# Sixteen small attention heads: values by fours, all maxima first, 128-row stacks, one filler product per maximum

## Chip, cores and metric

One core of one Trainium2 chip runs the whole program. The metric is the device time of one execution in microseconds. A loop inside the program works through 32 batches of 256 tokens with 128 features, two batches at a time.

## What is computed

Two transformer layers with adaptive normalisation stand one behind the other. Layer 0 has an attention of 8 heads (called A here) and then a block of two local-attention layers with rotary embedding (B0 and B1, each with a gated feed-forward part). Layer 1 has the attention that matters here (called C), and then a feed-forward part with 4-bit rounding (D). C has sixteen heads of eight features, without a mask:

```
q = (x @ W_q.T).reshape(B, L, 16, 8)   # L = 256; k and v likewise
q = _apply_rope(q, sin, cos); k = _apply_rope(k, sin, cos)
scores = jnp.einsum('blhd,bshd->bhls', q, k) / math.sqrt(8)
weights = jax.nn.softmax(scores, axis=-1)
out = jnp.einsum('bhls,bshd->blhd', weights, v).reshape(B, L, 128)
return out @ W_o.T
```

## The kernel before

**Two lanes.** Batches run in two lanes (0 and 1), each with its own buffers and four PSUM banks. A lane's work is a fixed list of steps: A, B0, B1, C, D, and while D of one batch runs, the first steps of the lane's next batch are mixed in. Lane 1 is behind lane 0, so that one lane's C lies beside other stages of the other lane: lane 0's C beside lane 1's B1, lane 1's C beside lane 0's D and its next A.

**The order is written out by hand.** Each of five queues (SP, PE, ACT, DVE, POOL) takes its steps in the order of a list `TURNS`: run lengths that say how many steps of lane 0, then of lane 1, then of lane 0 and so on. Within a queue nothing overtakes; between queues semaphores count. A bank is handed on by pairs of `filled` and `taken` counters; `bank_uses` says which bank each product goes to.

**Stage C before.** q and k are each split into three bf16 parts (`C.split`, on POOL for q and on DVE for k), bounced through HBM by six DMAs and read back by four, so that each head has a stack of 72 rows (nine products of parts, eight features each) in `k_heads`. Three more rows at the top carry the negated maximum: on the q side its three bf16 parts, on the k side ones (`c_rows`, loaded by the SP queue at the head of `C.stack`, line 661). `c_steps` gives the order of the core:

- `max n` (PE line 792, DVE line 1213): two products of 75 rows give the scores of one head, 256 by 256, in one bank; DVE takes the maximum of each row. Banks 0 and 1 take turns.
- `rows g`: DVE splits eight heads' negated maxima into bf16 parts (lines 1222 to 1228), PE turns them into rows (line 800), ACT copies them, SP puts them into the stack (line 685).
- `weights n` (PE line 809, ACT line 1062): two products of 75 rows give the scores transposed and with the maximum taken off; ACT takes the exponential into a buffer. Four buffers take turns.
- `values n` (PE line 823): for two heads, four float32 products of 32 columns by 256 in two column tiles of TensorE (`tile_position=(0, rows)`), accumulated in bank 3 (`C.O`). A float32 product shows as two records in the profile: 32 of these products are 64 records in each C.

The order is: maxima 0 to 7, rows 0, maxima 8 to 11, then weights 0 to 15, with maxima 12 to 15 between weights 0 to 3 (all four of these weights go to bank 2), rows 1 behind the last maximum, and values 0 to 7 by pairs of heads.

Other lines that the prediction speaks of: A, B0 and B1 take their softmax by pairs of heads: `scores` (PE lines 839 and 844), maximum (DVE lines 1236, 1237), exponential (ACT line 1048), `turn` (PE line 856), `values` (PE lines 886 and 869). The plain float32 products of 256 columns are at line 899, D's gate and up products at line 892, the result of B1's feed-forward part at DVE line 1389.

Of the kernel before, what the change touches and what calls it, by code (L numbers as in the profile page):

```python
# [13 lines left out]
P = 128  # L14
# [10 lines left out]
CPAIRS = CHEADS // 2  # L25
CROWS = 3
CSTACK = CROWS + 9 * CDH
CSLOT = 16
C_BESIDE = 12
# [32 lines left out]
def c_steps():  # L62


    steps = [("max", n) for n in range(CGROUP)] + [("rows", 0)] + [("max", n) for n in range(CGROUP, C_BESIDE)]
    for k in range(CHEADS):
        steps.append(("weights", k))
        if C_BESIDE + k < CHEADS:
            steps.append(("max", C_BESIDE + k))
        if C_BESIDE + k == CHEADS - 1:  # L70
            steps.append(("rows", 1))
        if k >= 3 and k % 2:
            steps.append(("values", k // 2 - 1))
    return steps + [("values", CPAIRS - 1)]


def bank_uses():
# [15 lines left out]
    def core_c():  # L93
        for part, n in c_steps():
            if part == "max":
                uses.append((f"CS{n}", n % 2))
            elif part == "rows":
                uses.append((f"CN{n}", 2 - 2 * n))
            elif part == "weights":
                uses.append((f"CT{n}", 2 if n < CHEADS - C_BESIDE else n % 3))  # L100
        uses.append(("C.O", 3))
# [69 lines left out]
BEFORE_C = (out_phases("B1") + geglu_phases(1) + [("x_of_B",)] + norm_phases(4)  # L171
# [71 lines left out]
def in_turns(turns, steps):  # L243

    at = [0, 0]
    for n, run in enumerate(turns.split()):
        L = n % LANES
        for i, step in steps[L][at[L]:at[L] + int(run)]:
# [9 lines left out]
        "start": (  # L258
            "0 1 1 1 1 1 1 1 2 1 2 1 2 1 4 3 1 3 2 1 2 1 2 1 2 1 4 1 5 2 1 1 1 2 1 2 3 1 1 2 3 1 2 1 17 1 1 2 6 1 "
            "2"  # L260
        ),
        "loop": "60 66 6 25 24 2 44 4 15 6 2 9 6 46 48 47",
        "end": (
# [7 lines left out]
        "start": "0 1 1 1 2 1 1 4 1 2 2 1 1 3 1 3 9 3 3 1 3 1 1 2 3 2 4 1 1 1 1 1 1 1 3 2 11 1 9 1 9 1 2",  # L271
        "loop": (
# [5 lines left out]
        ),  # L278
        "end": (
# [7 lines left out]
        "start": "2 4 1 1 2 1 1 1 1 2 1 1 2 2 1 2 1 1 6 4 4 1 3 1 1 2 3 2 3 1 4 3 5 1 4 1 8 1 9 1 5 1 2",  # L287
        "loop": (
# [4 lines left out]
        ),  # L293
        "end": (
# [7 lines left out]
        "start": "0 1 2 2 2 5 1 2 3 2 3 1 6 1 2 1 1 1 1 1 1 4 1 1 2 1 1 1 2 1 5 1 1 2 1 1 4 1 2 1 15 1 2 1 9 1 2",  # L302
        "loop": (
# [4 lines left out]
        ),  # L308
        "end": (
# [7 lines left out]
        "start": "2 1 3 1 2 1 3 2 4 1 1 2 1 4 2 2 3 2 3 1 2 1 1 2 1 1 2 4 3 1 5 1 2 1 5 2 7 1 5 1 10 1 1 1 1",  # L317
        "loop": (
            "6 11 1 1 4 4 1 2 2 1 1 3 4 3 9 4 3 2 3 3 23 23 3 10 25 2 16 3 12 1 11 30 35 1 3 26 3 27 3 16 10 4 1 "
            "4 2 10 1 4 3 1 4 2 5 1 3 2 3 2 3 1 2 1"  # L320
        ),
        "end": (
# [15 lines left out]
def build(nc, ctx, a, out, n_batch):  # L338
# [163 lines left out]
    def weights_c(L, at):  # L502

        return (probsT if at % 4 < 2 else probs)[L][:, at % 2, :]
# [137 lines left out]
    def _(sp):  # L642
# [6 lines left out]
        def phase_step(L, i, phase, *args):  # L649
# [6 lines left out]
            elif phase == "C.stack":  # L656
                sp.wait_ge(s_ksplit[L], 5 * i + 1)
                n, = args
                if n == 0:
                    sp.wait_ge(s_ksplit[L], 5 * i + 1)  # L660
                    sp.dma_start(k_heads[L][0:CROWS].rearrange("p a n -> p (a n)"), a["c_rows"]).then_inc(
                        s_stack[0][L], 16)
# [98 lines left out]
    def _(pe):  # L761
# [20 lines left out]
        def core_step(L, i, core, part, n):  # L782
# [29 lines left out]
            else:  # L812
# [4 lines left out]
                for at in (2 * n, 2 * n + 1):  # L817
                    pe.wait_ge(*is_taken(L, i, f"CT{at}"))
# [743 lines left out]
```

## Time and profile before

| | us |
|---|---|
| median of 3 runs | 4685.1 (4674.24 to 4686.61) |
| the profiled execution | 4683.94 |
| its span, first to last instruction | 4682.1 |
| one pass of the loop (first `max` product of lane 0 at 556.6, then at 843.6) | 287.0 |
| PE busy, DVE busy, ACT busy, POOL busy | 3766.3 (80%), 2934.0 (63%), 2448.2 (52%), 834.8 (18%) |
| mean granted TensorE clock | 0.890 of full |

In every view PE is TensorE's products, PEld its weight loads, DVE the vector engine, ACT the scalar engine, POOL the third one, SP the queue that issues DMAs. A line number is that of the kernel before. "x8" is a count of records. Brackets at the end of a row give the idle time of the engine just before it and what ended it. The granted clock is a share of 2.4 GHz; 0.50 is 1.2 GHz.

### The profile page before, as it was taken

The page shows a single profiled execution, that of the slowest core. Times are in us where ns is not written, and L with a number is a line of the kernel's source. Part 1 is how long each engine was busy: PE and PEld are TensorE (multiplying, and loading weights), DVE is VectorE, ACT ScalarE, POOL GpSimd, SP SyncE. Part 2 cuts the span into 40 slices and gives each one's busy share as a digit, 9 for nine tenths or more (in the row PEclk, how much of TensorE's full clock was granted, in tenths as well). Part 3 has the DMA queues.
Part 4 walks back from the last instruction along what each step waited for, and adds up shares of the span by engine and source line. Part 5 has one row for each costly group of instructions (what it writes and reads, how often), then busy time and mean ns, then how long its engine had stood idle before and what let it go on. Part 6 is the DMA issues. An engine that isn't in the chain of part 4 may idle for free. (4 is left out here: it accounts for less than half of the span.)

```text
span 4682.1 us, 82305 instructions
## 1 busy us (share of the span) xinstructions
PE 3766.3 (80%) x20833; PEld 2213.4 (47%) x20833; DVE 2934.0 (63%) x8376; ACT 2448.2 (52%) x7044; POOL 834.8 (18%) x968
## 2 busy tenths in 40 slices
PE   4788888888878878888787888888788887887876
PEld 3444444445444444444454454454444444444543
DVE  3666666565665666666656666666666666666665
ACT  2545546455554645546455464555545555464553
POOL 0212212021120211202112021211202112021120
PEclk9889989898898989989899898988989989898987
DMA  2010000101001010000100001000010100001001
GB/s 72 1 44 5 23 25 2 45 4 33 15 5 42 4 43 5 22 24 4 44 5 22 26 2 44 5 23 25 2 45 4 44 5 22 24 4 44 3 14 32
DMA packets 120031, 100.15 MB, mean 21 GB/s; under 512 B 13730, under 2 KB 109324, under 8 KB 119436
## 3 DMA queue, kind: packets, MB, share of 16 engines
q1 hardware_dynamic: 119532, 94.26, 7.0%
q8 instruction: 220, 3.60, 0.3%
q14 instruction: 279, 2.29, 0.2%
HBM read 51.50 MB, written 41.94 MB: 20 GB/s over the span
## 5 line engine op out<-in xcount | busy, mean ns | idle before, releaser
L1048 ACT ACTIVATE probs<-banks,negmax 128x128 f32<-128x128 f32 (+1 forms) x1536 | 626.0, 428 | 334.3 <-DVE negmax L1237 333.0
L1062 ACT ACTIVATE probsT<-banks 128x384 f32<-128x384 f32 (+1 forms) x1056 | 506.5, 526 | 438.3 <-PE banks L856 237.3
L754 POOL TENSOR_TENSOR probsT<-rz,one_col 128x256 f32<-128x256 f32 x384 | 233.8, 614 | 1902.6 <-DVE rz L1243 1902.6
L1236 DVE TENSOR_REDUCE negmax<-banks 128x1 f32<-128x128 f32 x768 | 218.7, 285 | 501.1 <-PE banks L844 496.6
L856 PE MATMUL banks<-ident,probs 128*128 128x128 f32 x2304 | 366.6, 295 | 167.7 <-DVE qk_sin L1247 115.3
L717 POOL TENSOR_TENSOR qk_cos<-qk_cos,qk_sin 128x512 f32<-128x512 f32 x256 | 324.9, 1269 | 933.3 <-DVE qk_sin L1344 933.3
L892 PE MATMUL banks<-wqkv_b,shifted 128*128 128x512 f32 x768 | 409.8, 650 | 64.8 <-DVE shifted L1325 61.8
L1213 DVE TENSOR_REDUCE neg_c<-banks 128x2 f32<-128x512 f32 x512 | 339.1, 684 | 110.1 <-PE banks L792 103.3
L856 PEld LDWEIGHTS banks<-ident,probs 128*128 128x128 f32 x2304 | 267.1, 148 | 279.9 <-issue 177.3
L844 PE MATMUL banks<-kT,qT 64*128 64x128 f32 (+1 forms) x3072 | 380.8, 369 | 0.0
L869 PE MATMUL banks<-probsT,v_ab 128*64 128x256 f32 (+1 forms) x3072 | 360.0, 358 | 0.0
L1048 ACT ACTIVATION_READ_ACCUMULATOR probs<-banks,negmax 128x1 f32 x1536 | 328.2, 214 | 0.0
L1247 DVE TENSOR_TENSOR qk_sin<-banks,hT 128x256 f32<-128x256 f32 x384 | 162.2, 422 | 265.0 <-ACT hT L1062 174.8
L1237 DVE TENSOR_REDUCE negmax<-banks 128x1 f32<-128x256 f32 x768 | 318.5, 415 | 0.0
L792 PE MATMUL banks<-k_heads 75*128 75x256 bf16 x1024 | 253.4, 352 | 79.5 <-DVE neg_c L1213 45.3
L844 PEld LDWEIGHTS banks<-kT,qT 64*128 64x128 f32 x3072 | 214.6, 197 | 132.8 <-issue 132.8
L886 PE MATMUL banks<-ident,probsT 128*128 128x128 f32 x896 | 192.9, 304 | 103.2 <-ACT probsT L1062 57.6
L869 PEld LDWEIGHTS banks<-probsT,v_ab 128*64 128x64 f32 x3072 | 196.7, 143 | 133.5 <-issue 83.0
L1098 ACT ACTIVATE k_heads<-banks 128x512 f32<-128x512 f32 x256 | 152.7, 596 | 195.7 <-PE banks L892 139.4
L1072 ACT ACTIVATE rstd<-mean_var,eps_col 128x2 f32<-128x2 f32 x192 | 56.6, 295 | 376.4 <-DVE mean_var L1273 374.1
L892 PEld LDWEIGHTS banks<-wqkv_b,shifted 128*128 128x128 f32 x768 | 141.8, 203 | 195.4 <-issue 105.2
L839 PE MATMUL banks<-mask_bf,ident_bf 128*128 128x384 bf16 x768 | 201.0, 346 | 20.9 <-ACT kT L1062 16.9
(172 smaller groups left out, 7075.3 us busy)
## 6 DMA issues: line engine op xcount, KB each, us to landing
bounce<-probs SPq DMA_DIRECT2D x192, 192.0 KB, 2.8
k_heads<-bounce SPq DMA_DIRECT2D x128, 288.0 KB
x_in<-in_x SPq DMA_DIRECT2D x32, 128.0 KB, 2.1
out_x<-x_out SPq DMA_DIRECT2D x32, 128.0 KB, 1.9
wqkv_b<-in_wqkv_b SPq DMA_DIRECT2D x1, 1536.0 KB
k_heads<-in_c_rows SPq DMA_DIRECT2D x32, 48.0 KB
k_heads<-neg_rows SPq DMA_DIRECT2D x64, 12.0 KB
wqkv_a<-in_wqkv_a SPq DMA_DIRECT2D x1, 768.0 KB
```

The source lines that it names most:

```text
L717: g.tensor_tensor(qk_cos[L][:, u, :], qk_cos[L][:, u, :], qk_sin[L][:, u % 2, :], ALU.add).then_inc(s_rotsum[L], 1)
L754: g.tensor_tensor(spread_rz(L).rearrange("p t (a d) -> p t a d", d=DH), both, one_col[:].unsqueeze(2).unsqueeze(3).broadcast_to([P, NT, 2, ...
L792: last = mm(ps(L, name)[:, t * T:(t + 1) * T], q[:, h, t * P:(t + 1) * P], k[:, h, :], start=True, stop=True)
L844: last = mm(ps(L, f"S{p}.{a}")[:, cols], qT[L][rows, c, t * P:(t + 1) * P], kT[L][rows, c, 0:(t + 1) * P], start=False, stop=True, tile_po ...
L856: last = tp(ps(L, name)[:, n * P:(n + 1) * P], pair_probs[L][:, 2 * (p % 2) + a, n * P:(n + 1) * P], ident[:])
L869: last = mm(acc[DH * a:DH * (a + 1), s * P:T], v_ab[L][:, s, 2 * c + a, :], probsT[L][:, a, s * T:s * T + T - s * P], start=(s == 0), stop ...
L892: mm(ps(L, name)[:, 0:w.shape[-1]], src[:, t * P:(t + 1) * P], w, start=True, stop=True).then_inc(sem_filled(L, name), 1)
L1048: last = f(pair_probs[L][:, b, cols], ps(L, f"S{p}.{a}")[:, cols], ACT.Exp, bias=negmax[L][:, b, t:t + 1], accum_out=z[L][:, b, t:t + 1])
L1062: f(dst, src, func).then_inc(sem_taken(L, name), 1)
L1213: v.tensor_reduce(neg_c[L][:, C_ORDER[n], :], ps(L, name).rearrange("p (t n) -> p t n", t=NT), AX_X, ALU.max, negate=True).then_inc(sem_ta ...
L1236: v.tensor_reduce(negmax[L][:, b, 0:1], both[:, a, 0:P], AX_X, ALU.max, negate=True)
L1237: v.tensor_reduce(negmax[L][:, b, 1:2], both[:, a, P:3 * P], AX_X, ALU.max, negate=True).then_inc(s_max[L], 1)
```

## The change

- `values n` takes four heads in four column tiles: 16 records in a row, four steps in each C instead of eight. The exponentials get eight buffers instead of four: four slots of `qk_cos` (free in C) join the old ones.
- All sixteen maxima stand ahead of the first exponential. `rows` is cut in two: `neg g` (the split on DVE) stays behind the eighth and the sixteenth maximum, `rows g` (product, copy, DMA) comes two maxima later, and for the second group behind weights 2. The weights take turns through banks 2, 0 and 1 from the first on.
- The stacks have 128 rows: 72 of data, three for the maxima, 53 of zeros on both sides. `c_rows` is now 56 rows (896 KB instead of 48) and its DMA is a step of its own, `C.rows`, directly behind `x_of_B`, when B1's feed-forward part has been taken.
- Ahead of each maximum's two products PE issues one filler: identity by 256 columns of the mask, in bf16, into bank 3, whose result is overwritten by the values.
- The run lengths of all five queues are new.

Cut to its core:

```diff
 def c_steps():
-    steps = [("max", n) for n in range(CGROUP)] + [("rows", 0)] + [("max", n) for n in range(CGROUP, C_BESIDE)]
+    steps = [("max", n) for n in range(CGROUP)] + [("neg", 0), ("max", CGROUP), ("max", CGROUP + 1), ("rows", 0)]
+    steps += [("max", n) for n in range(CGROUP + 2, CHEADS)] + [("neg", 1)]
     for k in range(CHEADS):
         steps.append(("weights", k))
-        if C_BESIDE + k < CHEADS:
-            steps.append(("max", C_BESIDE + k))
-        if C_BESIDE + k == CHEADS - 1:
+        if k == 2:
             steps.append(("rows", 1))
-        if k >= 3 and k % 2:
-            steps.append(("values", k // 2 - 1))
-    return steps + [("values", CPAIRS - 1)]
+        if k >= 5 and k % 4 == 1:
+            steps.append(("values", k // 4 - 1))
+    return steps + [("values", CQUADS - 1)]
...
+            elif phase == "C.rows":
+                sp.wait_ge(*is_taken(L, i, "B1.y"))
+                sp.dma_start(k_heads[L][C_DATA:P].rearrange("p a n -> p (a n)"), a["c_rows"]).then_inc(s_stack[0][L], 16)
...
-            q, k = stacks[L][0:CSTACK, 0], stacks[L][0:CSTACK, 1]
+            q, k = stacks[L][:, 0], stacks[L][:, 1]
...
+                if n == 0:
+                    pe.wait_ge(*is_free(L, i, "C.O"))
+                mm(ps(L, "C.O")[:, 0:C_FILL], ident_bf[:], mask_bf[:, 0, 0:C_FILL], start=True, stop=True)
...
-                for at in (2 * n, 2 * n + 1):
+                four = range(4 * n, 4 * n + 4)
+                for at in four:
                     pe.wait_ge(*is_taken(L, i, f"CT{at}"))
                 for s in range(NT):
-                    for at in (2 * n, 2 * n + 1):
+                    for at in four:
```

In the new order of the PE queue two places can be read off that the prediction uses. Lane 1's `scores 0` and `turn 0` of B0, and the same two of B1, now follow each other with no product of either lane between them; before, lane 0's second v product of B1 stood in the one place and lane 0's `C.qk` in the other. And lane 1's `C.qk`, which stood between lane 0's values 3 and weights 10, now stands behind lane 0's `C.tok`, the first product after its C; lane 1's first maximum, which stood behind lane 0's `tok 5`, stands behind `tok 0` of lane 0's next batch.

## Rows read from the trace of the kernel before

**Rows 1.** The page, part 1: busy time of each engine.
```profile
PE 3766.3 (80%) x20833; PEld 2213.4 (47%) x20833; DVE 2934.0 (63%) x8376; ACT 2448.2 (52%) x7044; POOL 834.8 (18%) x968
```
**Rows 2.** Windows of one pass: from:to, length, busy PE PEld DVE ACT POOL, clock, DMA.
```profile
585.00:595.00 10.00, 9.87 (x72) 5.33 (x70) 4.79 (x8) 5.39 (x10) 3.41 (x5) 1.00 0.36 104
601.00:621.00 20.00, 15.72 (x56) 6.68 (x57) 15.91 (x45) 7.03 (x17) 0.19 (x1) 0.50 0.09 24
625.00:635.00 10.00, 10.00 (x70) 5.74 (x66) 5.60 (x10) 4.87 (x10) 0.00 (x0) 1.00 0.00 0
```
**Rows 3.** Window of the microsecond in which the clock falls.
```profile
597.00:598.00 1.00, 0.52 (x1) 0.50 (x2) 0.00 (x0) 0.34 (x1) 0.00 (x0) 0.63 0.52 61
```
**Rows 4.** Timeline: lane 0's weights, exponentials and values (start, length).
```profile
588.87 1.06 PE L823 MATMUL banks<-probsT,v_c 128*32 128x256 f32 x8
589.86 0.61 PE L809 MATMUL banks<-k_heads 75*128 75x256 bf16 x4
590.29 1.09 ACT L1062 ACTIVATE probsT<-banks 128x512 f32<-128x512 f32 x2 [0.44 <-PE banks L809]
590.40 1.06 PE L823 MATMUL banks<-probs,v_c 128*32 128x256 f32 x8
```
**Rows 5.** Timeline: twelve records of plain float32 products, full clock.
```profile
627.32 2.75 PE L899 MATMUL banks<-hT,wqkv_a 128*128 128x256 f32 x12
```
**Rows 6.** Groups by line and form: busy us, mean ns, idle before.
```profile
L823 PE MATMUL banks<-probsT,v_c 128*32 128x256 f32 x1024 | 137.1, 389 | 4.3 <-issue 1.2
L1213 DVE TENSOR_REDUCE neg_c<-banks 128x2 f32<-128x512 f32 x512 | 339.1, 684 | 110.1 <-PE banks L792 103.3
L792 PE MATMUL banks<-k_heads 75*128 75x256 bf16 x1024 | 253.4, 352 | 79.5 <-DVE neg_c L1213 45.3 <-DMA k_heads<-bounce 31.9
L800 PE MATMUL banks<-ident_bf,neg_parts 128*48 128x128 bf16 x64 | 16.2, 254 | 41.4 <-DVE neg_parts L1228 40.8
```
**Rows 7.** Timeline: maxima's products at full clock (lane 0), at half (lane 1).
```profile
556.64 0.61 PE L792 MATMUL banks<-k_heads 75*128 75x256 bf16 x4
603.38 1.06 PE L792 MATMUL banks<-k_heads 75*128 75x256 bf16 x4
```
**Rows 8.** Timeline: D's gate product at half clock, its up product at full.
```profile
617.66 2.71 PE L892 MATMUL banks<-wg_q,qk_sin 128*128 128x352 f32 x4
621.29 1.35 PE L892 MATMUL banks<-wu_q,qk_sin 128*128 128x352 f32 x4
```
**Rows 9.** Timeline: lane 1's weights 0 and 3, with maxima between.
```profile
613.14 0.63 PE L809 MATMUL banks<-k_heads 75*128 75x256 bf16 x2
...
617.20 0.61 PE L809 MATMUL banks<-k_heads 75*128 75x256 bf16 x2
```
**Rows 10.** Timeline: lane 1 from B1's end to its first maximum; lane 0's `C.tok`.
```profile
579.98 0.48 DVE L1389 SCALAR_TENSOR_TENSOR yT<-banks,b,yT 128x256 f32<-128x256 f32 x1
586.51 1.99 PE L899 MATMUL banks<-hT,w_c 128*128 128x256 f32 x8
590.65 3.52 SPq L667 DMA_DIRECT2D bounce<-probs  x6
594.79 0.65 PE L886 MATMUL banks<-ident,probsT 128*128 128x128 f32 x4
596.34 1.56 SPq L675 DMA_DIRECT2D k_heads<-bounce  x4
601.60 0.61 PE L792 MATMUL banks<-k_heads 75*128 75x256 bf16 x2 [1.57 <-DMA k_heads<-bounce]
```
**Rows 11.** DMA issues by line: count, KB each.
```profile
k_heads<-bounce SPq DMA_DIRECT2D x128, 288.0 KB
k_heads<-in_c_rows SPq DMA_DIRECT2D x32, 48.0 KB
```
**Rows 12.** Timeline: one pair's softmax, from its first maximum to its last exponential.
```profile
500.94 0.29 DVE L1236 TENSOR_REDUCE negmax<-banks 128x1 f32<-128x128 f32 x1 [1.79 <-PE banks L844]
503.11 0.22 ACT L1048 ACTIVATION_READ_ACCUMULATOR probs<-banks,negmax 128x1 f32 x1
```

More of the change, by code:

```diff
@@ L25 @@
 CPAIRS = CHEADS // 2
+CQUADS = CHEADS // 4
+C_FILL = 256
 CROWS = 3
-CSTACK = CROWS + 9 * CDH
+C_DATA = 9 * CDH
+CSTACK = C_DATA + CROWS
 CSLOT = 16
-C_BESIDE = 12
 C_PARTS = [(2, 0, 0), (2, 1, 0), (4, 0, 1), (5, 0, 2), (4, 1, 1), (5, 1, 2)]
@@ L93, in core_c @@
     def core_c():
+        turn = 2
         for part, n in c_steps():
@@ L96, in core_c @@
                 uses.append((f"CS{n}", n % 2))
[L97 to L100, printed above, removed]
+            elif part == "rows" and n == 0:
+                uses.append((f"CN{n}", 2))
+            elif part in ("rows", "weights"):
+                uses.append((f"CN{n}" if part == "rows" else f"CT{n}", turn))
+                turn = (turn + 1) % 3
         uses.append(("C.O", 3))
@@ L170 @@
 BEFORE_B1 = out_phases("B0") + geglu_phases(0) + rotary_phases(1)
-BEFORE_C = (out_phases("B1") + geglu_phases(1) + [("x_of_B",)] + norm_phases(4)
+BEFORE_C = (out_phases("B1") + geglu_phases(1) + [("x_of_B",), ("C.rows",)] + norm_phases(4)
             + [("C.qk",), ("C.v",), ("C.split",)] + [("C.stack", n) for n in range(len(C_PARTS) + CGROUPS)])
@@ L257 @@
     "sync": {
[L258 to L262, printed above, removed]
+        "start": "9 1 2 1 1 1 3 1 2 1 6 1 4 3 1 1 1 3 1 1 3 1 1 1 3 2 2 1 4 1 4 1 3 1 2 1 1 1 1 1 4 1 2 2 1 2 6 4 2",
+        "loop": "51 1 10 2 6 1 13 49 11 16 65 103 40 20 8 12",
         "end": (
[4 rows of a table removed]
[4 rows of a table added]
         ),
@@ L270 @@
     "tensor": {
-        "start": "0 1 1 1 2 1 1 4 1 2 2 1 1 3 1 3 9 3 3 1 3 1 1 2 3 2 4 1 1 1 1 1 1 1 3 2 11 1 9 1 9 1 2",
+        "start": "0 1 1 1 3 3 1 1 2 1 1 1 1 2 2 1 3 2 5 4 2 4 4 1 2 1 1 2 3 1 3 3 4 1 1 1 7 1 3 1 8 1 12",
         "loop": (
[5 rows of a table removed]
[5 rows of a table added]
         ),
         "end": (
[4 rows of a table removed]
[3 rows of a table added]
         ),
@@ L286 @@
     "scalar": {
-        "start": "2 4 1 1 2 1 1 1 1 2 1 1 2 2 1 2 1 1 6 4 4 1 3 1 1 2 3 2 3 1 4 3 5 1 4 1 8 1 9 1 5 1 2",
+        "start": "0 1 1 3 3 1 5 1 1 2 3 3 1 1 4 2 1 1 1 3 1 2 3 1 2 1 1 2 2 1 1 1 3 1 4 2 6 1 2 1 2 1 7 1 5 1 10",
         "loop": (
[4 rows of a table removed]
[4 rows of a table added]
         ),
         "end": (
[4 rows of a table removed]
[4 rows of a table added]
         ),
@@ L301 @@
     "vector": {
-        "start": "0 1 2 2 2 5 1 2 3 2 3 1 6 1 2 1 1 1 1 1 1 4 1 1 2 1 1 1 2 1 5 1 1 2 1 1 4 1 2 1 15 1 2 1 9 1 2",
+        "start": "0 2 2 1 2 1 3 1 1 5 3 1 2 1 1 1 2 3 1 1 9 1 1 5 1 2 3 1 2 1 1 1 1 2 5 1 5 1 9 1 14 1 1",
         "loop": (
[4 rows of a table removed]
[4 rows of a table added]
         ),
         "end": (
[4 rows of a table removed]
[4 rows of a table added]
         ),
@@ L316 @@
     "gpsimd": {
-        "start": "2 1 3 1 2 1 3 2 4 1 1 2 1 4 2 2 3 2 3 1 2 1 1 2 1 1 2 4 3 1 5 1 2 1 5 2 7 1 5 1 10 1 1 1 1",
+        "start": "4 1 4 3 1 2 1 1 1 1 1 2 1 1 1 1 2 1 3 1 2 1 1 1 3 1 1 2 2 1 2 1 1 4 3 3 1 2 1 1 16 1 3 1 4 1 10",
         "loop": (
-            "6 11 1 1 4 4 1 2 2 1 1 3 4 3 9 4 3 2 3 3 23 23 3 10 25 2 16 3 12 1 11 30 35 1 3 26 3 27 3 16 10 4 1 "
-            "4 2 10 1 4 3 1 4 2 5 1 3 2 3 2 3 1 2 1"
+            "0 8 2 3 1 1 2 6 8 2 2 1 12 4 1 3 5 3 3 3 23 17 1 6 57 13 1 3 5 23 35 27 6 5 3 4 9 27 1 1 3 2 13 32 3 "
+            "3 4 3 2 4 2"
         ),
         "end": (
[4 rows of a table removed]
[4 rows of a table added]
         ),
@@ L502, in weights_c @@
     def weights_c(L, at):
+        if at % 8 < 4:
+            return qk_cos[L][:, at % 4, :]
         return (probsT if at % 4 < 2 else probs)[L][:, at % 2, :]
@@ L658, in phase_step @@
                 n, = args
[L659 to L662, printed above, removed]
                 if n < len(C_PARTS):
@@ L674, in phase_step @@
                 for w in range(2):
-                    sp.dma_start(stacks[L][CROWS:CSTACK, w, heads, :], bounce[L][w].rearrange(
+                    sp.dma_start(stacks[L][0:C_DATA, w, heads, :], bounce[L][w].rearrange(
                         "a b (d h) n -> (a b d) h n", h=CHEADS)[:, heads, :]).then_inc(s_stack[g][L], 16)
@@ L684, in core_step @@
                 sp.wait_ge(*is_taken(L, i, f"CN{n}"))
-                sp.dma_start(stacks[L][0:CROWS, 0, CGROUP * n:CGROUP * (n + 1), :], neg_rows[L][:, n, :]).then_inc(
+                sp.dma_start(stacks[L][C_DATA:CSTACK, 0, CGROUP * n:CGROUP * (n + 1), :], neg_rows[L][:, n, :]).then_inc(
                     s_rows[n][L], 16)
@@ L811, in core_step @@
                 last.then_inc(sem_filled(L, name), 1)
-            else:
+            elif part == "values":
                 if n == 0:
                     pe.wait_ge(*is_taken(L, i, "C.v"))
-                    pe.wait_ge(*is_free(L, i, "C.O"))
-                for at in (2 * n, 2 * n + 1):
+                four = range(4 * n, 4 * n + 4)
+                for at in four:
                     pe.wait_ge(*is_taken(L, i, f"CT{at}"))
                 for s in range(NT):
-                    for at in (2 * n, 2 * n + 1):
+                    for at in four:
                         h = C_ORDER[at]
@@ L826, in core_step @@
                                   stop=(slot == 1 and s == NT - 1), tile_position=(0, rows), skip_group_check=True)
-                if n == CPAIRS - 1:
+                if n == CQUADS - 1:
                     last.then_inc(sem_filled(L, "C.O"), 1)
@@ L1214, in core_step @@
                                 ALU.max, negate=True).then_inc(sem_taken(L, name), 1)
-            elif part == "rows":
+            elif part == "neg":
                 neg = neg_c[L][:, CGROUP * n:CGROUP * (n + 1), :].rearrange("p h t -> p (h t)")
@@ L1509, in shape_constants @@
     c["c_rope"] = np.stack([cosc * s, sinc * s, cosc, sinc]).astype(f)
-    ones = np.full((CROWS, CHEADS * T // 2), 0x3F803F80, np.uint32).view(f)
-    c["c_rows"] = np.concatenate([np.zeros_like(ones), ones], 1)
+    rows = np.zeros((P - C_DATA, 2, CHEADS * T // 2), np.uint32)
+    rows[:CROWS, 1] = 0x3F803F80
+    c["c_rows"] = rows.view(f).reshape(P - C_DATA, CHEADS * T)
     return c
```

65 rows, old and new, of the table TURNS are left out of this document.

## The prediction

> **What bounds the kernel now.** I began with the busy times [rows 1]: no engine is full. PE leads with 80%, but its durations are those of pipelined records, so the number says only that PE has the most to do. The second look was at windows of one pass, because C is where the change is. In lane 0's and in lane 1's stretch of exponentials and values PE is busy for 9.87 and 10.00 of 10 us, at full clock, while DVE and ACT stand near half [rows 2]. In these stretches PE sets the pace, and a product less there is time won for both lanes. In lane 1's stretch of maxima, 601 to 621, it is another: PE and DVE are each busy for nearly 16 of 20 us, and the granted clock is 0.50, which is 1.2 GHz [rows 2]. It had fallen at 597 to 598, when PE had one product in a microsecond [rows 3]. The third look was at the timeline of single steps, to price them.
>
> **The sum goes against the profiled execution's 4684 us**, 1 us below the median of the runs. There are 32 stages C (16 in each lane), and I count a pass of the loop 16 times.
>
> **Values by fours.** Two heads' weights and values now take PE from 588.87 to 590.40, 1.53 us: 0.99 from the start of the values to the next weights and 0.54 from those to the next values; ACT needs 1.09 for the same two heads [rows 4]. So PE is the slower of the two, 3.06 us for four heads. How much do column tiles overlap? Twelve plain float32 records take 2.75 us; with the 0.4 us that a lone record lasts, (2.75 - 0.4) / 11 = 0.21 each [rows 5]. The eight records of one values step take 1.06 us in four pairs, (1.06 - 0.39) / 3 = 0.22 for a pair [rows 4, 6]. A second tile is thus free today. With four tiles no row shows anything. At best the third and fourth are free too: sixteen records in the 0.99 us of eight. At worst only two run at a time: 0.99 + 4 x 0.22 = 1.87. I take 1.2, near the lower end, because the second tile cost nothing. Four heads then need 2 x 0.54 + 1.2 = 2.28 us on PE, ACT 2 x 1.09 = 2.18. Saved: 0.78 us, four times in each of 32 stages, **100 us**. The bounds: 113 where ACT sets the pace (3.06 - 2.18 = 0.88), 14 where only two tiles overlap (0.11).
>
> On the third tile the Trainium skill has a number, in "TensorE: Matmul & The Clock Gate", section "Measured speedup vs the span model": three column tiles gave 2.38 times the throughput of one. Carried to four tiles at the same efficiency that is 3.2, a values step of about 1.27 us by my estimate, and a saving of 0.71 x 128 = 91 us. For two tiles the trace shows no such loss (0.22 against 0.21 us), so the row decides, and what four do is for the next trace to show.
>
> **`neg` before `rows`.** PE waited 41.4 us in all ahead of the 64 rows products, for DVE's last part [rows 6]. Two maxima now stand between. They cover the four small DVE steps, but the wait can go over to the second group, which comes in the midst of the weights. I take half, **20 us** saved; bounds 0 and 41.
>
> **Filler products.** 512 of them. At half clock four such records take 1.06 us and two 0.62 [rows 7, 9], so one of 256 bf16 columns costs 0.22 us there; at full clock half of it, 0.11, as D's products show [rows 8]. All on the path, that is 56 us at full and 113 at half clock. But a maximum costs DVE 0.684 us, and PE waited 79.5 us ahead of the maxima's products [rows 6]: in lane 1's stretch, where DVE is busy, the filler falls into that wait. In lane 0's stretch PE has pair steps of lane 1 to do, and a filler is paid: 256 x 0.11 = 28. I take **20 us** lost; bounds 0 and 113. The 53 rows of zeros I price at **0**: a record of 128 rows and 128 columns has a mean of 254 ns, one of 75 rows and 256 columns 352 [rows 6], so length goes with columns and clock, and rows have no price that these show, nor a gain but by the clock.
>
> **The clock.** The fillers should bring it back early in the maxima. What does it cost now? D's gate products, four records, take 2.71 us at half clock, and the up products of the same size 1.35 at full [rows 8]: 1.36 us. The maxima themselves go by DVE's 0.684 us, which no clock changes. I take 1.9 us a pass, **30 us**; bounds 0 and half of the 15.7 us that PE is busy at half clock [rows 2], 126.
>
> **All maxima first.** The four that move ahead take 4 x 0.684 = 2.7 us of DVE. In exchange, weights 0 to 3, which wait for one bank and for maxima between them, come every (617.20 - 613.14) / 3 = 1.35 us [rows 9]; with three banks in turn ACT's 0.55 sets their pace. 4 x 1.35 = 5.4 before, 2.7 + 4 x 0.6 = 5.1 after: **0**. If nothing lay beside the four, 128 x 0.684 = 88 us lost.
>
> **`C.rows`.** 896 KB instead of 48. The read-back of 4 x 288 KB takes from 596.34 until before 601.60, 5.3 us, so these rows would take some 4.1 us [rows 10, 11]. From the end of B1 at 580.5 to the first bounce at 590.65 there are 10 us [rows 10], which cover it: **0**. On SP the step now stands ahead of the load of the next x and waits for B1's result; behind it are only steps of the same lane that come later anyway. Without the cover: 4.1 x 32 = 131.
>
> **The order.** Between a pair's first maximum and its last exponential lie 503.33 - 500.94 = 2.4 us [rows 12]. In two places a pass nothing of PE covers this any more. What stood there, one v product (0.65 us) and `C.qk` (1.99 us [rows 10]), goes into other gaps: **15 us** lost, bounds 0 and 2.64 x 16 = 42. The later `C.qk` of lane 1 is dearer. From its start to lane 1's first maximum are 601.60 - 586.51 = 15.1 us, and it now begins behind lane 0's `C.tok`; from there to the first maximum are 601.60 - 594.79 = 6.8 us today [rows 10]. So lane 1's maxima come up to 15.1 + 0.65 - 6.8 = 8.9 us later as lane 0 counts. Lane 0's steps towards D run undisturbed meanwhile, and get that far ahead. I take 1.3 us a pass, **20 us** lost; bounds 0 and 142.
>
> The sum: -100 - 20 - 30 + 20 + 15 + 20 = -95, and 4684 - 95 is about **4590 us**.
>
> **The rivals.**
>
> *Two tiles at a time, or the exponentials.* If the four tiles overlap no more than two do, or if ACT, which also has the other lane's work, sets the pace of four heads at nearly 3 us, the first term shrinks to 14: 4684 - 14 + 5 = 4675, within 0.3% of no change. For it: nothing in the trace has four tiles, and ACT would be at 2.18 of 2.28 us. Against: ACT is busy for about half of both stretches [rows 2]. The Trainium skill names this way of going in "TensorEngine Tiling (Array Packing)", section "PSUM Bottleneck": after a speedup by tiles the copying out of PSUM may become the bound. By the rows ACT comes within 5% of PE, so the rule would take the rest of the gain but not what I count.
>
> *The waits of the two lanes fall together (slower).* Place: lane 0's way from `C.tok` to `tok 0`, lane 1's split, bounce and read-back. Both have little for PE. Today the bounce lies beside lane 0's exponentials, with PE busy for 9.87 of 10 us [rows 2, 10]; in the new order it doesn't. Price: the whole 8.9 us a pass, 142 us in place of 20. That is 4590 + 122 = 4712. It decides above about 7 us a pass. For it: lane 0's chain has few products and DVE does most. Against: what lane 0 does undisturbed there it needn't do later.
>
> *The clock stays up further.* If the half-clock stretch goes altogether and its PE time is on the path, 126 instead of 30: 4494. Against: DVE is as busy as PE there.
>
> **How the numbers follow.** The forecast has 0.57, between 4520 and 4650; the two-tile or ACT case 0.16, half of it still faster by a little; the case of the lanes 0.17, of which 0.04 would leave the time where it is; the clock 0.10. A measurement of this kernel can tell about 0.3%, 14 us, from no change. So: faster 0.57 + 0.10 + 0.08 = 0.75; same 0.08 + 0.04 = 0.12; slower 0.13. The range goes from the clock case at 4500 to 4695: it leaves out the slower case and the far end of the clock's. The likeliest case's own range is 4520 to 4650.
>
> **What would show it.** Right: values steps of sixteen records in about 1.2 us, four a stage; PE's idle time ahead of the rows product under half of 41 us; a granted clock of 1 within lane 1's maxima; a pass near 281 us. Wrong: values steps near 1.9 us; a clock of 0.50 through the maxima in spite of the fillers; a stretch of several microseconds between lane 0's `C.tok` and lane 1's first maximum with PE nearly idle; waits on the DMA of `C.rows`.

## Result and profile after

The changed kernel takes 4571.07 us (median of 4 runs, 4562.78 to 4573.26), the kernel before 4684.08 beside it: a ratio of 0.9753, 95% interval 0.9741 to 0.9764. That is 113 us less, inside the likeliest case's own range (4520 to 4650) and 19 us below the forecast. The profiled execution is one of 4562.78 us, with a span of 4561.0 us and a mean granted clock of 0.929 (before 0.890).

Busy times, from the page of the kernel after, against [rows 1]:

```profile
PE 3557.5 (78%) x21345; PEld 2181.8 (48%) x21345; DVE 2932.6 (64%) x8376; ACT 2432.7 (53%) x7044; POOL 843.9 (19%) x968
```

PE has 512 products more, the fillers, and is busy for 209 us less; the others stand where they stood.

Groups of the kernel after by line and form (826 are the values, 812 the weights, 792 the fillers, 795 the maxima's products, 803 the rows products, 1216 the maximum on DVE), against [rows 6]:

```profile
L1216 DVE TENSOR_REDUCE neg_c<-banks 128x2 f32<-128x512 f32 x512 | 327.4, 685 | 45.2 <-PE banks L795 41.1
...
L795 PE MATMUL banks<-k_heads 128*128 128x256 bf16 x1024 | 219.7, 306 | 24.3 <-DVE neg_c L1216 17.1
...
L812 PE MATMUL banks<-k_heads 128*128 128x256 bf16 x1024 | 161.4, 274 | 3.2 <-DMA k_heads<-neg_rows 1.4 <-ACT qk_cos L1065 0.5 <-ACT probs L1065 0.2
...
L792 PE MATMUL banks<-mask_bf,ident_bf 128*128 128x256 bf16 x512 | 157.9, 308 | 23.7 <-DMA k_heads<-bounce 23.7
...
L826 PE MATMUL banks<-qk_cos,v_c 128*32 128x256 f32 x1024 | 68.5, 385 | 3.1 <-ACT qk_cos L1065 1.1
...
L826 PE MATMUL banks<-probsT,v_c 128*32 128x256 f32 x512 | 67.7, 385 | 12.5 <-ACT probs L1065 12.5
...
L803 PE MATMUL banks<-ident_bf,neg_parts 128*48 128x128 bf16 x64 | 15.2, 238 | 9.5 <-ACT qk_cos L1065 5.8 <-DVE neg_parts L1231 3.7
```

Two readings. PE's wait ahead of the rows products is 9.5 us where it was 41.4. And PE now has a wait that it hardly had: 12.5 us ahead of the values, for the exponentials (`ACT probs`); before, the groups of the values had 4.3 and 1.2 us of idle time in all. This wait comes with the new order and not with the fours: with pairs in the same order it is 11.1 us (`e5_pairs_new_order`, below).

Timeline of the kernel after, one pass of lane 0's C and lane 1's way to its first maximum (start, length), against [rows 4, 10]:

```profile
558.83 0.28 PE L792 MATMUL banks<-mask_bf,ident_bf 128*128 128x256 bf16 x1
...
576.91 1.07 PE L826 MATMUL banks<-qk_cos,v_c 128*32 128x256 f32 x16
...
577.91 0.61 PE L812 MATMUL banks<-k_heads 128*128 128x256 bf16 x4
...
588.38 0.41 PE L826 MATMUL banks<-probsT,v_c 128*32 128x256 f32 x2 [0.74 <-ACT probs L1065]
...
590.56 0.60 PE L889 MATMUL banks<-ident,probsT 128*128 128x128 f32 x4
...
591.45 1.99 PE L902 MATMUL banks<-hT,w_c 128*128 128x256 f32 x8 [0.30 <-ACT hT L1088]
...
595.94 3.25 SPq L667 DMA_DIRECT2D bounce<-probs  x6
...
601.61 1.56 SPq L675 DMA_DIRECT2D k_heads<-bounce  x4
...
606.85 0.39 PE L792 MATMUL banks<-mask_bf,ident_bf 128*128 128x256 bf16 x1 [0.43 <-DMA k_heads<-bounce]
...
835.43 0.28 PE L792 MATMUL banks<-mask_bf,ident_bf 128*128 128x256 bf16 x1
```

Sixteen records of four column tiles last 1.07 us, and the next weights start 1.00 us behind the values: eight records of two tiles lasted 1.06 and gave way after 0.99 [rows 4]. The third and the fourth tile are free here. From its first maximum to its `C.tok`, lane 0 takes 590.56 - 558.83 = 31.7 us; before, from 556.64 [rows 7] to 594.79 [rows 10], 38.2. From there to lane 1's first maximum it is the other way round: 606.85 - 590.56 = 16.3 us, against 6.8 [rows 10]. The pass, from one first maximum of lane 0 to the next, takes 835.43 - 558.83 = 276.6 us in place of 287. Passes differ: leaving out the last, they take 281.7 to 287.0 us in the kernel before and 274.0 to 280.4 in the kernel after, whose very first maximum stands some 9 us later; so 16 times this difference is more than the 113 us gained.

Windows of the kernel after (from:to, length, busy PE PEld DVE ACT POOL, clock, DMA): lane 0's exponentials and values, the stretch before lane 1's maxima, and then 20 us from lane 1's first maximum:

```profile
576.00:590.00 14.00, 12.38 (x113) 6.99 (x110) 6.09 (x26) 12.57 (x26) 0.00 (x0) 1.00 0.23 52
591.00:606.00 15.00, 6.26 (x27) 3.96 (x26) 9.19 (x28) 1.77 (x5) 3.54 (x6) 0.75 0.50 134
...
606.85:616.85 10.00, 8.99 (x44) 4.99 (x45) 9.31 (x26) 4.71 (x9) 0.00 (x0) 0.74 0.12 35
616.85:626.85 10.00, 9.92 (x70) 6.83 (x69) 9.80 (x21) 4.69 (x10) 0.00 (x0) 1.00 0.02 5
```

The same 20 us in the kernel before, from its lane 1's first maximum:

```profile
601.60:611.60 10.00, 7.15 (x27) 2.80 (x28) 8.56 (x23) 1.17 (x4) 0.19 (x1) 0.50 0.11 32
611.60:621.60 10.00, 9.17 (x33) 4.37 (x33) 7.77 (x24) 6.08 (x11) 0.00 (x0) 0.52 0.01 3
```

The clock comes back within lane 1's maxima: 0.74 and then 1.00, where it stayed near 0.50. Lane 0's maxima had lost clock too, which the prediction didn't look at. The 20 us from lane 0's first maximum, in the kernel before and in the kernel after:

```profile
556.64:576.64 20.00, 16.86 (x86) 9.65 (x85) 14.93 (x39) 9.68 (x24) 0.61 (x1) 0.83 0.01 1
...
558.83:578.83 20.00, 17.93 (x137) 10.84 (x136) 16.47 (x47) 9.93 (x33) 1.23 (x2) 1.00 0.05 14
```

In lane 0's exponentials ACT is now as busy as PE, where it stood at half [rows 2]. And in the 15 us after lane 0's `C.tok` PE is busy for 6.26: the bare stretch that the slower rival foresaw is there, and the kernel is faster all the same.

Of the DMAs, the load of the next x, which now stands behind the 896 KB, lands 7.0 us (median) after its issue, where it landed after 2.1.

### The profile page after: what moved, and what is told of

Read it like the earlier page. It is cut to its first block and busy times, and to the rows that moved or that the text cites. A ratio compares the mean times of both kernels' runs of the same rounds, so it can differ in the third digit from the quotient of the medians.

```text
span 4561.0 us, 83325 instructions
## 1 busy us (share of the span) xinstructions
PE 3557.5 (78%) x21345; PEld 2181.8 (48%) x21345; DVE 2932.6 (64%) x8376; ACT 2432.7 (53%) x7044; POOL 843.9 (19%) x968
## 5 line engine op out<-in xcount | busy, mean ns | idle before, releaser
L1065 ACT ACTIVATE probsT<-banks 128x384 f32<-128x384 f32 (+1 forms) x928 | 436.1, 521 | 244.7 <-PE banks L859 219.4
L895 PE MATMUL banks<-wqkv_b,shifted 128*128 128x512 f32 x768 | 394.7, 634 | 129.5 <-DVE shifted L1328 80.3
L859 PEld LDWEIGHTS banks<-ident,probs 128*128 128x128 f32 x2304 | 256.9, 145 | 287.1 <-issue 165.2
L1216 DVE TENSOR_REDUCE neg_c<-banks 128x2 f32<-128x512 f32 x512 | 327.4, 685 | 45.2 <-PE banks L795 41.1
L872 PE MATMUL banks<-probsT,v_ab 128*64 128x256 f32 (+1 forms) x3072 | 337.5, 341 | 0.0
L795 PE MATMUL banks<-k_heads 128*128 128x256 bf16 x1024 | 219.7, 306 | 24.3 <-DVE neg_c L1216 17.1
L889 PE MATMUL banks<-ident,qk_cos 128*128 128x128 f32 x1024 | 180.6, 336 | 48.1 <-POOL qk_cos L727 35.9
```

The lines of the kernel that those rows point to most:

```text
L795: last = mm(ps(L, name)[:, t * T:(t + 1) * T], q[:, h, t * P:(t + 1) * P], k[:, h, :], start=True, stop=True)
L859: last = tp(ps(L, name)[:, n * P:(n + 1) * P], pair_probs[L][:, 2 * (p % 2) + a, n * P:(n + 1) * P], ident[:])
L872: last = mm(acc[DH * a:DH * (a + 1), s * P:T], v_ab[L][:, s, 2 * c + a, :], probsT[L][:, a, s * T:s * T + T - s * P], start=(s == 0), stop ...
L895: mm(ps(L, name)[:, 0:w.shape[-1]], src[:, t * P:(t + 1) * P], w, start=True, stop=True).then_inc(sem_filled(L, name), 1)
L1065: f(dst, src, func).then_inc(sem_taken(L, name), 1)
L1216: v.tensor_reduce(neg_c[L][:, C_ORDER[n], :], ps(L, name).rearrange("p (t n) -> p t n", t=NT), AX_X, ALU.max, negate=True).then_inc(sem_ta ...
```

## Experiments

The total fits the forecast, but the sum could be right for the wrong reasons. So its terms were taken out one at a time: from the changed kernel, and as parts put alone into the kernel before. All medians below stand against the kernel before run beside them (4687.54, 4689.33 and 4686.53 us in three groups); a ratio is known to about 0.2%, some 9 us.

### Fillers and rows of zeros, out of the new kernel

`e1_no_filler` leaves out the filler:

```diff
-                mm(ps(L, "C.O")[:, 0:C_FILL], ident_bf[:], mask_bf[:, 0, 0:C_FILL], start=True, stop=True)
```

> The changed kernel without the sixteen filler products of each C. My sum has 30 us won by the clock and 20 us paid for the fillers: without them the time goes from 4571 to about 4581, the granted clock falls from 0.93 towards 0.90, and it stays at 0.50 through lane 1's maxima. If the fillers are only a cost: about 4550, with the clock as it is. If the clock is where most of the gain came from: 4620 or more.

`e3_rows75` keeps the filler, and the products read the 75 rows with data; the 896 KB are still loaded:

```diff
-            q, k = stacks[L][:, 0], stacks[L][:, 1]
+            q, k = stacks[L][0:CSTACK, 0], stacks[L][0:CSTACK, 1]
```

> The changed kernel with products over 75 rows of the stacks instead of 128 (the DMA of the 56 rows stays). My sum priced the rows at 0: 4571 within 14 us, clock 0.93. If the rows of zeros help to keep the clock up: the clock falls and the time rises to 4581 or more.

`e4_rows75_no_filler` has both edits.

> Both taken away: products over 75 rows and no fillers. If only the fillers act, as in the run without them (4581 by my sum). If rows and fillers both act on the clock, later than either alone.

| kernel | median us | ratio, 95% | mean clock |
|---|---|---|---|
| after | 4571.07 | 0.9753 (0.9741 to 0.9764) | 0.929 |
| `e1_no_filler` | 4593.62 | 0.9802 (0.9783 to 0.9821) | 0.911 |
| `e3_rows75` | 4618.45 | 0.9850 (0.9832 to 0.9868) | 0.910 |
| `e4_rows75_no_filler` | 4650.18 | 0.9926 (0.9905 to 0.9946) | 0.896 |

The fillers are worth 23 us with 128 rows and 32 with 75. The rows of zeros, which I had priced at nothing, are worth 47 us with fillers and 57 without; both together 79. Where time goes shows in the windows of 20 us from lane 1's first maximum. In `e3_rows75`:

```profile
609.12:619.12 10.00, 9.36 (x34) 4.98 (x35) 7.76 (x22) 3.54 (x9) 0.00 (x0) 0.50 0.12 34
619.12:629.12 10.00, 9.91 (x62) 6.95 (x60) 9.45 (x20) 4.37 (x9) 0.00 (x0) 0.92 0.01 2
```

In `e1_no_filler`:

```profile
609.58:619.58 10.00, 8.78 (x27) 3.41 (x27) 8.34 (x24) 4.03 (x9) 0.00 (x0) 0.50 0.12 32
619.58:629.58 10.00, 9.90 (x63) 6.59 (x63) 9.59 (x21) 4.82 (x10) 0.00 (x0) 0.91 0.01 3
```

In `e4_rows75_no_filler`:

```profile
613.33:623.33 10.00, 8.79 (x27) 3.41 (x27) 8.33 (x24) 4.03 (x9) 0.00 (x0) 0.50 0.11 31
623.33:633.33 10.00, 9.90 (x45) 6.78 (x46) 8.46 (x19) 3.74 (x8) 0.00 (x0) 0.76 0.01 2
```

With one of the two gone the first ten microseconds run at 0.50 throughout, and in the next ten the clock is back early (0.91, 0.92); with both gone it is 0.76 there. Of these four only the kernel with both has 0.74 and then 1.00. DVE, which takes the maxima, gets more done by it: it is busy for 19.1 of the 20 us in the kernel after and for 17.2 in `e3_rows75`, 1.9 us of the 3 that the 47 us make in a pass. For lane 0's maxima in this pass one of the two is enough: the 20 us from the first run at 1.00 in `e1_no_filler` and in `e3_rows75`, and at 0.74 in `e4_rows75_no_filler`:

```profile
562.64:582.64 20.00, 17.91 (x96) 10.35 (x97) 15.08 (x38) 6.51 (x21) 1.22 (x2) 0.74 0.05 13
```

That the rows act by the clock and not by the length of a product shows in the weights of `e3_rows75`, which run mostly at full clock:

```profile
L812 PE MATMUL banks<-k_heads 75*128 75x256 bf16 x1024 | 163.3, 276 | 3.7 <-DMA k_heads<-neg_rows 2.2 <-ACT qk_cos L1065 0.5 <-ACT probs L1065 0.2
```

276 ns with 75 rows, 274 with 128.

### More fillers

`e12_more_fillers` fills lane 1's and lane 0's wait for the stacks too, with 8 fillers at `C.split` and 3 at each of the eight `C.stack` steps:

```diff
+            elif phase in ("C.split", "C.stack"):
+                if phase == "C.split":
+                    pe.wait_ge(*is_free(L, i, "C.O"))
+                for _ in range(8 if phase == "C.split" else 3):
+                    mm(ps(L, "C.O")[:, 0:C_FILL], ident_bf[:], mask_bf[:, 0, 0:C_FILL], start=True, stop=True)
```

> The changed kernel with more fillers: eight at each lane's split step and three at each of its eight stack steps, where PE has little else. If the clock is what the stretch between C.tok and the first maximum still loses (0.50 from 598.7 to 612.1): 20 to 40 us less, 4530 to 4550, clock 0.95. If the fillers stand in the way of lane 0's chain there, 32 of them at 0.11 to 0.22 us a lane: 4571 to 4650.

4614.80 us, ratio 0.985 (0.9833 to 0.9866): 44 us more than the new kernel, at a mean clock of 0.940. The group of the added fillers:

```profile
L988 PE MATMUL banks<-mask_bf,ident_bf 128*128 128x256 bf16 x1024 | 164.1, 314 | 0.0
```

PE is busy with them for 164 us, and on balance they cost more than the higher clock gives back. Which lane's fillers stand in whose way was not tried apart.

### Values: how much do the tiles overlap, and what is it worth?

`e2_two_tiles` was to let only two column tiles run at a time, by the order of the records in a step:

```diff
-                for s in range(NT):
-                    for at in four:
+                for two, s in ((0, 0), (0, 1), (2, 0), (2, 1)):
+                    for at in four[two:two + 2]:
```

> The changed kernel with the sixteen records of a values step taken as two heads and then two heads, so that only two column tiles can overlap; order of the steps as changed. My sum: a values step goes from 1.07 us to about 1.95, 0.78 us of it on the path of four heads, so 4571 + 100 = about 4670. If ACT has set the pace in this stage by now, or the gain came from the new order: below 4610.

4568.04 us, ratio 0.9748 (0.9731 to 0.9766): the new kernel's time. Its timeline tells why:

```profile
577.00 1.09 PE L826 MATMUL banks<-qk_cos,v_c 128*32 128x256 f32 x16
...
588.51 0.41 PE L826 MATMUL banks<-probsT,v_c 128*32 128x256 f32 x2 [0.74 <-ACT probs L1065]
588.54 0.41 PE L826 MATMUL banks<-probs,v_c 128*32 128x256 f32 x2
588.75 0.39 PE L826 MATMUL banks<-probsT,v_c 128*32 128x256 f32 x2
```

The sixteen records still take 1.09 us. The edit didn't undo what it was meant to: records of the second pair of tiles ran beside those of the first although they stood behind them. In the last step, where the pairs read different buffers, the second pair (`probs`) starts at 588.54, 0.03 us after the first (`probsT`) and ahead of six of the first pair's eight records, which come from 588.75 on. That nothing overtakes within a queue is thus true of the kernel's steps as they are written, but not of one step's products in different tiles. So the values were put back to pairs outright, one pair behind each second weights step, on PE alone (`e5_pairs_new_order`), and in the other direction the kernel before was given fours at every second values step, with eight buffers (`e6_fours_old_order`):

```diff
-            elif part == "values":
+            if part == "weights" and n >= 3 and n % 2 or (part, n) == ("values", CQUADS - 1):
+                n = n // 2 - 1 if part == "weights" else CPAIRS - 1
...
-                four = range(4 * n, 4 * n + 4)
+                two = (2 * n, 2 * n + 1)
```

> The changed kernel with the values by pairs again: each pair's eight records stand behind the next odd weights, as in the kernel before, in the new order of all queues. The run before this one showed that the order of sixteen records in one step does not keep the four tiles apart, so this one sets other products between the pairs. My sum (fours are worth 100 us): 4670. If the clock has most of the gain and ACT or DVE the pace here: 4610 or less.

```diff
+        if at % 8 < 4:
+            return qk_cos[L][:, at % 4, :]
...
-                for at in (2 * n, 2 * n + 1):
+                if n % 2 == 0:
+                    return
+                four = range(2 * n - 2, 2 * n + 2)
+                for at in four:
```

> The kernel before with the values by fours alone: every second values step takes four heads, eight buffers, everything else and the order of all queues as before. My sum: 4684 - 100 = about 4585. If the whole of the change but rows and fillers is worth 37 us, as the run with neither says (4687 to 4650): 4650 or more.

`e5_pairs_new_order` takes 4688.08 us, ratio 0.9999 (0.9988 to 1.001): without the fours the whole gain is gone, and they are worth 117 us in the new order, whose run lengths came with them. `e6_fours_old_order` takes 4631.29, ratio 0.988 (0.9865 to 0.9895): in the old order they are worth 58. What takes their place there is in the groups of `e6_fours_old_order` (828 values, 811 weights, 794 the maxima's products):

```profile
L794 PE MATMUL banks<-k_heads 75*128 75x256 bf16 x1024 | 253.4, 351 | 88.0 <-DVE neg_c L1218 45.1 <-DMA k_heads<-bounce 40.2
...
L811 PE MATMUL banks<-k_heads 75*128 75x256 bf16 x1024 | 194.4, 302 | 23.2 <-DMA k_heads<-neg_rows 9.2 <-ACT qk_cos L1067 8.9 <-ACT probs L1067 3.8
...
L828 PE MATMUL banks<-qk_cos,v_c 128*32 128x256 f32 x1024 | 70.3, 393 | 3.8 <-issue 2.3
...
L828 PE MATMUL banks<-probsT,v_c 128*32 128x256 f32 x512 | 68.5, 389 | 17.0 <-ACT probs L1067 17.0
```

and, for the same places, in two groups of the kernel before:

```profile
L809 PE MATMUL banks<-k_heads 75*128 75x256 bf16 x1024 | 194.0, 301 | 6.4 <-ACT probsT L1062 3.9 <-ACT probs L1062 0.9 <-DMA k_heads<-neg_rows 0.2
...
L823 PE MATMUL banks<-probs,v_c 128*32 128x256 f32 x1024 | 136.7, 388 | 1.2 <-ACT probs L1062 1.2
```

and of the values of `e5_pairs_new_order`:

```profile
L826 PE MATMUL banks<-probs,v_c 128*32 128x256 f32 x512 | 67.7, 385 | 11.1 <-ACT probs L1065 11.1
```

Ahead of weights and values PE waits 44 us in all in `e6_fours_old_order` (29.7 of them for exponentials, 9.2 for the DMA of the rows) and 12 in the kernel before (with the 4.3 of [rows 6]); in the new order it waits 19 with fours (3.2 + 3.1 + 12.5) and 12 with pairs (0.3 + 0.5 + 11.1). So fours bring 32 us of waiting in the old order and 7 in the new. Ahead of the maxima the wait for the stacks grows by 8 in the old order (40.2 against 31.9 [rows 6]) and stays where it was in the new (23.7 against 23.2). Where PE's idle time counts in full, these are 25 and 8 of the 59 us that separate 58 from 117; what the rest is was not settled.

### The other half alone, and the parts together in the old order

`e7_fill_old_order` is the kernel before with 128 rows and fillers, values by pairs:

```diff
+                sp.wait_ge(*is_taken(L, i, "B1.y"))
+                sp.dma_start(k_heads[L][C_DATA:P].rearrange("p a n -> p (a n)"), a["c_rows"]).then_inc(s_stack[0][L], 16)
...
-            q, k = stacks[L][0:CSTACK, 0], stacks[L][0:CSTACK, 1]
+            q, k = stacks[L][:, 0], stacks[L][:, 1]
...
+                mm(ps(L, "C.O")[:, 0:C_FILL], ident_bf[:], mask_bf[:, 0, 0:C_FILL], start=True, stop=True)
```

(The 896 KB are loaded at SP's `C.qk` step.) `e9_fours_fill_old_order` has this edit and that of `e6_fours_old_order`: everything but the order. `e8_all_but_order` also moves rows product 0, its copy and its DMA two maxima later, within the old order:

```diff
-            elif part == "rows":
+            if (part, n) == ("rows", 0):
+                return
+            if (part, n) in (("max", CGROUP + 1), ("rows", 1)):
+                n = 0 if part == "max" else 1
```

> The kernel before with 128-row stacks and one filler per maximum, order and values as before (the DMA of the rows stands at the step that loads the next x). In the new order rows and fillers together were worth 79 us. If they act by the clock in lane 1's maxima alone, whatever the order: about 4610, clock near 0.92, and 1.0 within lane 1's maxima. If it is the new order that lets them act: 4670 or more.

> The kernel before with fours, 128-row stacks and fillers, the rows product where it was, order of the queues as before. Alone, fours gave 58 us and rows with fillers 41 in this order. If they add up: 4689 - 99 = 4590, 10 us ahead of the run that also moved the rows product (there PE waited 43 us for the DMA of the rows ahead of the first weights). If moving the rows product helped there after all: 4610 or more.

> The kernel before with fours, 128-row stacks, fillers, and the rows product of the first group two maxima later; twelve maxima ahead and four between the first weights, order of the queues as before. If the parts add up and the new order with all maxima first is worth nothing or costs (my 35 us): 4571 or below, to 4540. If the new order has a part in the gain: 4590 or more.

| kernel | median us | ratio, 95% | mean clock |
|---|---|---|---|
| `e6_fours_old_order` | 4631.29 | 0.9880 (0.9865 to 0.9895) | 0.890 |
| `e7_fill_old_order` | 4647.94 | 0.9906 (0.9891 to 0.9921) | 0.920 |
| `e9_fours_fill_old_order` | 4589.85 | 0.9787 (0.9771 to 0.9803) | 0.919 |
| `e8_all_but_order` | 4600.56 | 0.9810 (0.9788 to 0.9832) | 0.913 |

In the old order the two halves add up: 58 + 41 = 99, and together they give 97. The new order with both is worth 19 more (4589.85 to 4571.07). Moving the rows product alone is no gain: about 11 us lost, with runs from 4588.89 to 4623.49, so hardly above what can be told; but the groups of `e8_all_but_order` show the exchange (818 weights, 809 rows product):

```profile
L818 PE MATMUL banks<-k_heads 128*128 128x256 bf16 x1024 | 182.7, 288 | 65.1 <-DMA k_heads<-neg_rows 43.2 <-ACT qk_cos L1075 16.6 <-ACT probs L1075 4.0
...
L809 PE MATMUL banks<-ident_bf,neg_parts 128*48 128x128 bf16 x64 | 16.1, 251 | 15.9 <-DVE neg_parts L1241 15.9
```

The wait for DVE falls from 41.6 in `e9_fours_fill_old_order` to 15.9, and the one for the DMA of the rows into the stack, ahead of the weights, grows from 9.9 to 43.2. With only two maxima left behind it, too little covers that DMA; in the new order six are left, and the same wait is 1.4 us. These waits speak for "all maxima first" as what makes the later rows product pay; the two were not tried apart in the new order.

The timelines show the length of lane 0's C, from the first maximum to `C.tok`, and then the way to lane 1's first maximum. `e5_pairs_new_order`:

```profile
571.37 0.28 PE L792 MATMUL banks<-mask_bf,ident_bf 128*128 128x256 bf16 x1
...
606.29 0.60 PE L889 MATMUL banks<-ident,probsT 128*128 128x128 f32 x4
...
622.95 0.39 PE L792 MATMUL banks<-mask_bf,ident_bf 128*128 128x256 bf16 x1 [0.79 <-DMA k_heads<-bounce]
```

`e9_fours_fill_old_order`:

```profile
554.94 0.28 PE L794 MATMUL banks<-mask_bf,ident_bf 128*128 128x256 bf16 x1
...
589.72 0.65 PE L894 MATMUL banks<-ident,probsT 128*128 128x128 f32 x4 [0.15 <-ACT probsT L1070]
...
596.85 0.39 PE L794 MATMUL banks<-mask_bf,ident_bf 128*128 128x256 bf16 x1 [1.89 <-DMA k_heads<-bounce]
...
834.83 0.28 PE L794 MATMUL banks<-mask_bf,ident_bf 128*128 128x256 bf16 x1
```

Lane 0's C: 34.9 us with pairs in the new order, 34.8 with fours in the old, 31.7 with fours in the new. The way from `C.tok` to lane 1's maximum: 16.7, 7.1 and 16.3. So the bare stretch belongs to the order, whatever the values do; the new order shortens lane 0's C by 3.1 us and lengthens the way behind it by 9.2, and still gains. Lane 0 loses nothing by the longer way: from its `C.tok` to its next first maximum are 835.43 - 590.56 = 244.9 us in the new order and 834.83 - 589.72 = 245.1 in `e9_fours_fill_old_order`.

### What lane 1's wait for its stacks costs

`e10_bounce_twice_new` issues each of lane 1's six bounces a second time, into a buffer that nobody reads, and the read-back waits for both; `e11_bounce_twice_old` is the same in the kernel before:

```diff
+                    if L == 1:
+                        also = again[w, m] if w == 0 else again[w, :, m]
+                        sp.dma_start(also.rearrange("r p n -> p r n"), parts[L][:, w, m, :].unsqueeze(1).broadcast_to(
+                            [P, 3, T])).then_inc(s_bounced[L], 16)
```

> The changed kernel with lane 1's six bounces issued twice (the second time into a buffer nobody reads; the read-back waits for both), some 3.3 us more between lane 1's split and its stacks. If lane 1's wait is bare in the new order, as PE's 2.7 of 10 us in that stretch look: 16 x 3.3 = 52 us more, 4623. If lane 0's chain sets the end of the stretch: within 15 us of 4571.

> The same doubling in the kernel before, where lane 0's exponentials stand beside lane 1's bounce. If they cover it: 4684 to 4700. If the wait is bare there as well: 4735, and the new order has made nothing worse.

4645.02 us, ratio 0.991 (0.9895 to 0.9924), and 4744.18, ratio 1.0129 (1.0111 to 1.0148): 74 us more in the new order and about 58 in the old. The timeline of `e10_bounce_twice_new`, first bounce, read-back and first maximum of lane 1:

```profile
603.60 0.39 SPq L670 DMA_DIRECT2D again<-probs  x1
...
613.25 1.56 SPq L680 DMA_DIRECT2D k_heads<-bounce  x4
...
618.93 0.39 PE L797 MATMUL banks<-mask_bf,ident_bf 128*128 128x256 bf16 x1 [4.84 <-DMA k_heads<-bounce]
```

and of `e11_bounce_twice_old`:

```profile
594.82 0.39 SPq L670 DMA_DIRECT2D again<-probs  x1
...
610.46 0.61 PE L797 MATMUL banks<-k_heads 75*128 75x256 bf16 x2 [7.04 <-DMA k_heads<-bounce]
```

In the new order the read-back comes 9.65 us after the first bounce, where it came 5.67 after it (601.61 - 595.94), and lane 1's first maximum 15.3 after it in place of 10.9: 4.4 us longer, 71 us in 16 passes, and it is paid in full. In the old order it is 15.6 in place of 10.95 [rows 10]: 4.7 us, 75 in 16 passes, of which about 58 are paid. So a longer bounce is paid for the most part before too, and what lane 0's exponentials cover of it is some 1 us a pass. How much a shorter one would have won was not tried.

## Why the prediction came out, and where it was wrong

The forecast was a sum of -95, and the time fell by 113. Its steps one by one:

- **Values by fours** (-100, the third and fourth tile taken at a fifth above free): the tiles are wholly free, and in the new order fours are worth 117, at the bound that I gave (113) within what can be told. The Trainium skill's figure, 2.38 times for three column tiles ("TensorE: Matmul & The Clock Gate", section "Measured speedup vs the span model"), from which I estimated a step of 1.27 us, isn't what these products show: the step is 1.00 us with four tiles and 0.99 with two; the measurement decides. What I had not said is that the worth hangs on the order: 58 in the old one.
- **The failed step: "The 53 rows of zeros I price at 0", and with it the clock's 30.** I looked at the length of records, which the rows don't change, and named the clock as the only way to a gain without giving it a size. Rows and fillers were -10 in the sum (20 lost for the fillers, 30 gained by the clock); they are worth 79 in the new order and 41 in the old. The rows of zeros have the larger part of it in the new order, 47 to 57; in the old one the two were not taken apart. What the runs show in the step's place is clock: lane 1's maxima go from 0.50 to 0.74 and 1.00, and lane 0's, which the sum leaves out, from 0.83 to 1.00. The bounds held it (126 for the clock, from lane 1's stretch alone), the value taken didn't.
- **`neg` before `rows`** (-20, bounds 0 and 41): PE's wait fell by 32 us. I took half because the wait could go over to the second group; of the 9.5 us that are left, 5.8 are a wait for an exponential (`ACT qk_cos`), which only the second group's product, amid the weights, has to wait for. What I had not named is that the wait can go over to the weights, which need the rows' DMA: it does where only two maxima remain (`e8_all_but_order`), not in the new order. What the 32 us are worth by themselves was not tried there.
- **The order** (+35, of it 20 for lane 1's later `C.qk`): no single price. With fours and fill, new order and moved `neg` together gain 19 over `e9_fours_fill_old_order`; with pairs and fill they lose 40 (4688.08 against 4647.94). The size that I read off was right: lane 1's first maximum stands 9.5 us later behind lane 0's `C.tok`, where I had up to 8.9. It costs lane 0 nothing on its way to its next C (244.9 us against 245.1), which is what I had named against the full price, and lane 0's C is shorter.
- **All maxima first** (0) and **`C.rows`** (0): the 896 KB don't show on lane 1's way to its stacks. From the first bounce to the first maximum are 606.85 - 595.94 = 10.9 us, and they were 10.95 before [rows 10]; only the load of the next x lands 7.0 us after its issue, in place of 2.1. The maxima were not tried alone.

So the sum came out by errors against each other, and that it is within 19 us is in part luck: 69 us too little for rows and clock and 17 for the fours, against an order that costs more when little else has changed. If the terms simply added, taking fours (117) and fill (79) from the new kernel would leave 4767, 83 above the kernel before; that kernel wasn't run, so this price of the order is a remainder, and from the other side the terms are 58, 41 and 19.

Of the rivals, *two tiles* falls with the 1.07 us. Its other half, the exponentials as the next bound, is partly true: ACT is busy for 12.57 of 14 us in lane 0's exponentials, but PE's waits ahead of weights and values grow by only 7 us with the fours in the new order. In the old order this takes part of the gain: PE waits 29.7 us for exponentials with fours, 6.0 with pairs. The Trainium skill's "TensorEngine Tiling (Array Packing)", section "PSUM Bottleneck", says that copying out of PSUM may bind once tiles have made the products faster. The old order's 29.7 us agree with it, in so far as the exponentials are what takes the weights' products out of PSUM. *The waits of the two lanes fall together* named a true place and a wrong ground: I held the bounce to be covered by lane 0's exponentials before, and `e11_bounce_twice_old` shows that they covered little of a longer one; what was already paid cannot be lost again. *The clock further* was nearer than its chance of 0.10 said: the half-clock stretch shrank, but didn't go (0.75 in 591 to 606). "A pass near 281" came out as 276.6. One sign of being wrong came in part, the stretch behind `C.tok` with PE busy for 6.26 of 15 us; the other signs came as the forecast has them.

None of the variants is faster than the changed kernel; `e2_two_tiles` is equal to it.

## What to carry to other kernels

Undo each part from the finished kernel and add it alone to the old one: here the two prices differ by a factor of two (58 and 117, 41 and 79), and a sum of terms that comes out right is no proof of its terms. Where a stretch runs at half clock, try rows filled with zeros and a filler per step: here they won 79 us that no product's length showed, while more fillers in a longer wait lost 44. Before a wait is called hidden, lengthen it and see who pays.

## What the runs showed of the hardware

- Rows of zeros won time by the clock: with 128 rows in place of 75, the same number of products and nearly the same mean for the weights (274 and 276 ns), the granted clock comes back to 1.00 (2.4 GHz) earlier in lane 1's maxima, and its mean is 0.929 against 0.910 (kernel after against `e3_rows75`).
- Column tiles run on their own: reordering sixteen records so that two tiles come first and the other two afterwards leaves the step at 1.09 us, and the second pair starts 0.03 us behind the first (`e2_two_tiles`). Four float32 tiles of 32 columns take the time of two.
- More clock isn't less time: the highest clocks of this study, 0.940 and 0.931, belong to kernels of 4614.80 and 4688.08 us.
